# Table rows selected in chunks of four, table loads on two queues, fill products in TensorE's early steps, and W in 32 loads

**Profile.** How to read it: one execution, slowest core, us unless ns; L and a number is a source line. 1 busy time by engine, 2 the same in 40 slices (tenths; PEclk the granted TensorE clock), 3 DMA queues, 4 the chain that set the end, 5 groups by cost and what they waited for, 6 DMA issues and landing times.

```text
span 87.7 us, 1229 instructions; the slowest of 8 cores (85.8 to 87.7 us)
## 1 busy us (share of the span) xinstructions
PE 65.9 (75%) x270; PEld 32.0 (36%) x270; DVE 62.5 (71%) x89; ACT 47.1 (54%) x347; POOL 63.7 (73%) x95
## 2 busy tenths in 40 slices
PE   0276599631889997999737499987799279898981
PEld 0250334120322443383222133222643243882870
DVE  0240059997433879999999999999979969955011
ACT  0500000111222633599999999987989598771510
POOL 3379899899899899899820099999999999960000
PEclk9999999998555579999999999999999999888888
DMA  0629999999999999999710000000000000000000
GB/s 8 118 43 292 256 286 364 331 345 312 309 347 338 312 288 346 326 298 353 229 38 0 4 0 4 0 0 0 0 0 0 0 11 0 0 0 0 0 0 0
DMA packets 5525, 12.19 MB, mean 139 GB/s; under 512 B 1791, under 2 KB 2432, under 8 KB 5518
## 3 DMA queue, kind: packets, MB, share of 16 engines
q1 hardware_dynamic: 3854, 11.25, 40.6%
q0 software_dynamic: 832, 0.85, 4.3%
q10 hardware_dynamic: 832, 0.01, 0.5%
HBM read 12.12 MB, written 0.00 MB: 138 GB/s over the span
## 4 chain that ended last, share of the span: by engine, by line
DVE 27%; PE 25%; POOL 20%; issue 10%; DMA 8%; ACT 5%; SPq 2%; DVEq 0%; ACTq 0%
POOL prod L278 20%; DVE prod L399 15%; PE left L349 9%; DMA whole<-in_tbl 8%; PE left L316 5%; DVE rows L439 4%; DVE z L412 4%; DVE prod L435 3%; PE left L372 2%; PE turned L363 2%; PE left L329 2%; ACT prod L483 2%; PE turned L296 2%; ACT x_stat L474 2%; SPq L243 1%
## 5 line engine op out<-in xcount | busy, mean ns | idle before, releaser
L349 PE MATMUL left<-w,x_stat 64*128 64x512 f32 (+4 forms) x174 | 39.3, 542 | 4.8 <-DVE prod L399 3.1
L483 ACT ACTIVATE prod<-prod 128x64 f32<-128x64 f32 x160 | 38.7, 244 | 6.0 <-DVE prod L399 5.9
L399 DVE TENSOR_TENSOR prod<-left,rows 128x1024 f32<-128x1024 f32 (+3 forms) x36 | 37.0, 1037 | 6.3 <-PE left L349 6.3
L278 POOL TENSOR_TENSOR prod<-prod 128x384 f32<-128x384 f32 (+5 forms) x38 | 26.4, 716 | 7.6 <-DVE prod L399 6.1
L483 ACT ACTIVATION_READ_ACCUMULATOR prod<-prod 128x1 f32 x160 | 30.1, 188 | 0.0
L268 POOL DMA_INDIRECT rows<-in_tbl,ids_sb x26 | 24.9, 956 | 6.2 <-issue 4.4
L349 PEld LDWEIGHTS left<-w,x_stat 64*128 64x128 f32 x174 | 16.6, 200 | 19.7 <-DVE prod L399 11.9
L412 DVE TENSOR_REDUCE z<-prod 128x12 f32<-128x192 f32 (+9 forms) x36 | 17.5, 491 | 1.7 <-POOL prod L278 1.4
L474 ACT COPY x_stat<-turned 128x128 f32<-128x128 f32 x16 | 4.0, 254 | 22.7 <-PE turned L296 22.6
L267 POOL MEMSET pause<- 128x470 f32 x23 | 11.7, 507 | 0.0
L329 PE MATMUL left<-whole,hot 125*128 125x512 f32 x12 | 9.0, 904 | 2.2 <-DMA whole<-in_tbl 2.2
(11 more groups left out here) (29 smaller groups left out, 19.3 us busy)
## 6 DMA issues: line engine op xcount, KB each, us to landing
w<-in_W SPq DMA_DIRECT2D x8, 736.0 KB, 20.6
w<-in_W SPq DMA_DIRECT2D x2, 704.0 KB, 10.5
whole<-in_tbl SPq DMA_DIRECT2D x6, 224.0 KB
w<-in_W_top SPq DMA_DIRECT2D x1, 1024.0 KB, 31.4
w<-in_W_top SPq DMA_DIRECT2D x1, 512.0 KB, 28.3
w<-in_W SPq DMA_DIRECT2D x1, 448.0 KB, 7.7
rows<-in_tbl,ids_sb POOLq DMA_INDIRECT x26, 6.7
w<-in_W SPq DMA_DIRECT2D x1, 192.0 KB, 6.8
```

Source lines behind the costliest of these rows:

```text
L278: fold = nc.gpsimd.tensor_tensor(terms[:, :, :, 0:width], terms[:, :, :, 0:width], terms[:, :, :, width:2 * width], ALU.add)
L349: last = nc.tensor.matmul(left[:, s % RING, bank, k:k + count, :].rearrange("p n e -> p (n e)"), x, w[at, DIM * place:DIM * (place + count ...
L399: nc.vector.tensor_tensor(out.rearrange("p h n e -> p h (n e)"), factor.rearrange("p h n e -> p h (n e)"), fields.unsqueeze(1).broadcast_t ...
L483: last = nc.scalar.activation(terms, terms, ACT.Copy, accum_out=z[:, col:col + 1])
```

**Timings so far.**

| what | value |
| --- | --- |
| time, median of 3 runs | 89.14 us (88.31 to 90.26) |
| profiled execution: time, and span of its slowest core | 89.55 us, 87.7 us |
| busy: PE, DVE, ACT, POOL | 75%, 71%, 54%, 73% |
| share of the chain of waits: DVE, PE, POOL, DMA | 27%, 25%, 20%, 8% |
| granted TensorE clock, 10 to 14 us, 14 to 24, 24 to 32, 32 to 40 | 1.00, 0.87, 0.53, 1.00 |
| PE busy in the same stretches | 4.00, 5.61, 7.50, 7.39 us |
| DVE busy in the same stretches | 2.09, 8.16, 4.17, 8.00 us |

**Reference program.**

```python
e = stack([tbl_f[ids[:, f]] for f in range(32)], axis=1)       # 1024 x 32 x 64
i, j = triu_indices(32, k=1)                                   # 496 pairs
left = einsum('bpd,pde->bpe', e[:, i], W)                      # W: 496 x 64 x 64
z = sum(left * e[:, j], axis=-1)                               # 1024 x 496
h = concatenate([z, dense_ctx], axis=1)                        # 1024 x 512
h = maximum(h @ W_top1 + b_top1, 0)                            # 512
h = maximum(h @ W_top2 + b_top2, 0)                            # 256
y = h @ W_top3                                                 # 1024 x 1
```

**Change tried.** A chunk now has four rows and each of the 125 partitions holds two chunks ("groups"), so that a table's selection is two one-hot products of 256 columns that add up in one bank. The picked chunk has half the width; VectorE multiplies it with the mask and adds its halves twice, in place of a multiply and a reduction. The one-hots are made in three pairs in place of four and two, and the third pair's spread lies in a bank of `left`. The last 13 partitions of each table are loaded by ScalarE's queue. TensorE does one product of 512 columns whose result nobody reads ahead of the selection, and one in the first step of each of the blocks 13 to 9. W comes in 32 loads, of 6 places and then of 8 (the last has 2).

```diff
-CHUNK, CHUNKS = 8, 125
-SHIFT = 3
+CHUNK, CHUNKS, SHIFT = 4, 250, 2
+GROUPS = 2
+HOLDERS = CHUNKS // GROUPS
 SPLIT = 112
-SPREAD_FIRST = 4
+FILL_BLOCKS = (13, 12, 11, 10, 9)
...
-W_FIRST, W_CHUNK = (6, 14, 22, 22), 23
+W_FIRST, W_CHUNK = (6,), 8
...
+FILL_STEPS = [first_step(m) for m in FILL_BLOCKS]
+
+
...
-        chunk_of = sb("chunk_of", [PART, 1])
+        chunk_of = sb("chunk_of", [PART, GROUPS])
         place_of = sb("place_of", [PART, CHUNK])
         mask = sb("mask", [PART, PICKED, CHUNK])
-        whole = sb("whole", [PART, PICKED, CHUNK * DIM])
-        hot = sb("hot", [PART, PICKED, ROWS])
+        whole = sb("whole", [PART, PICKED, GROUPS, CHUNK * DIM])
+        hot = sb("hot", [PART, PICKED, GROUPS, ROWS])
...
-        spread = [turned[0:CHUNKS, 0, :, :], turned[0:CHUNKS, 1, 0:PICKED - SPREAD_FIRST, :]]
+        last_bank = left[:, 2, 1, :, :].rearrange("p n e -> p (n e)").rearrange("p (n b) -> p n b", b=ROWS)
+        spread = [bank[0:HOLDERS, 0:2, :] for bank in (turned[:, 0, :, :], turned[:, 1, :, :], last_bank)]
...
         whole_in = [sem(f"whole_in{n}") for n in range(PICKED)]
         spread_ready, hot_made, mask_made = sem("spread_ready"), sem("hot_made"), sem("mask_made")
-        found_ready, masked, picked = sem("found_ready"), sem("masked"), sem("picked")
+        found_ready, masked, halved_pick, picked = sem("found_ready"), sem("masked"), sem("halved_pick"), sem("picked")
...
+        def table(n):
+
+            return tables[FIRST_PICKED + n].rearrange("(r g q) d -> r g (q d)", g=GROUPS, q=CHUNK)
+
...
         def _(sp):
             sp.dma_start(ids_sb[:, :], ids).then_inc(ids_in, 16)
             for n in PICK_ORDER:
-                table = tables[FIRST_PICKED + n].rearrange("(r q) d -> r (q d)", q=CHUNK)
-                sp.dma_start(whole[0:SPLIT, n, :], table[0:SPLIT, :]).then_inc(whole_in[n], 16)
-                sp.dma_start(whole[SPLIT:CHUNKS, n, :], table[SPLIT:CHUNKS, :]).then_inc(whole_in[n], 16)
+                sp.dma_start(whole[0:SPLIT, n, :, :], table(n)[0:SPLIT, :, :]).then_inc(whole_in[n], 16)
             for n, (first, end) in enumerate(W_LOADS):
                 cols = slice(DIM * first, DIM * end)
                 sp.dma_start(w[:, cols], W[:, cols]).then_inc(w_in[n], 16)
...
             pool.wait_ge(ident_zeroed, 1)
             nc.gpsimd.affine_select(out=ident[:, :], in_=ident[:, :], compare_op=ALU.not_equal, fill=1.0,
                                     base=0, pattern=[[-1, PART]], channel_multiplier=1).then_inc(ident_made, 1)
-            nc.gpsimd.iota(chunk_of[:, :], pattern=[[0, 1]], base=0, channel_multiplier=1,
+            nc.gpsimd.iota(chunk_of[:, :], pattern=[[1, GROUPS]], base=0, channel_multiplier=GROUPS,
                            allow_small_or_imprecise_dtypes=True).then_inc(chunk_numbers, 1)
             nc.gpsimd.iota(place_of[:, :], pattern=[[1, CHUNK]], base=0, channel_multiplier=0,
                            allow_small_or_imprecise_dtypes=True).then_inc(place_numbers, 1)
...
+            def fill(bank):
+
+                nc.tensor.matmul(bank.rearrange("p n e -> p (n e)"), ident[:, :],
+                                 ident[:, :].unsqueeze(1).broadcast_to([PART, BANK // PART, PART]), start=True, stop=True)
+
             pe.wait_ge(ident_made, 1)
+            fill(left[:, 0, 0, :, :])
             pe.wait_ge(ids_cast, 1)
             for k, n in enumerate(PICK_ORDER):
-                nc.tensor.transpose(spread[k // SPREAD_FIRST][:, k % SPREAD_FIRST, :],
-                                    parts_f[:, 0, n:n + 1].broadcast_to([PART, CHUNKS]), ident[:, :]).then_inc(spread_ready, 1)
+                nc.tensor.transpose(spread[k // 2][:, k % 2, :], parts_f[:, 0, n:n + 1].broadcast_to([PART, HOLDERS]),
+                                    ident[:, :]).then_inc(spread_ready, 1)
             for k, n in enumerate(PICK_ORDER):
-                pe.wait_ge(hot_made, k // SPREAD_FIRST + 1)
+                pe.wait_ge(hot_made, k // 2 + 1)
                 pe.wait_ge(whole_in[n], 32)
-                nc.tensor.matmul(left[:, k // 2, k % 2, :, :].rearrange("p n e -> p (n e)"), hot[0:CHUNKS, k, :],
-                                 whole[0:CHUNKS, n, :], start=True, stop=True).then_inc(found_ready, 1)
+                for g in range(GROUPS):
+                    last = nc.tensor.matmul(left[:, k // 2, k % 2, 0:CHUNK, :].rearrange("p n e -> p (n e)"),
+                                            hot[0:HOLDERS, k, g, :], whole[0:HOLDERS, n, g, :],
+                                            start=(g == 0), stop=(g == GROUPS - 1))
+                last.then_inc(found_ready, 1)
...
             for s, step in enumerate(STEPS):
                 if s >= RING:
                     pe.wait_ge(prod_ready, s - RING + 1)
                 else:
                     pe.wait_ge(masked, s + 1)
+                if s in FILL_STEPS:
+                    fill(left[:, s % RING, 0, :, :])
                 for u, (at, what, which) in enumerate(TRANSPOSES):
                     if at == s:
                         (turn_fields if what == "x" else turn_tile)(which, u)
...
                                     place_of[:, :].unsqueeze(1).broadcast_to([PART, PICKED, CHUNK]),
                                     ALU.is_equal).then_inc(mask_made, 1)
             dve.wait_ge(chunk_numbers, 1)
-            for b, (first, end) in enumerate(((0, SPREAD_FIRST), (SPREAD_FIRST, PICKED))):
-                dve.wait_ge(spread_ready, end)
-                nc.vector.tensor_tensor(hot[0:CHUNKS, first:end, :], spread[b],
-                                        chunk_of[0:CHUNKS, :].unsqueeze(2).broadcast_to([CHUNKS, end - first, ROWS]),
+            for p in range(PICKED // 2):
+                dve.wait_ge(spread_ready, 2 * p + 2)
+                nc.vector.tensor_tensor(hot[0:HOLDERS, 2 * p:2 * p + 2, :, :],
+                                        spread[p].unsqueeze(2).broadcast_to([HOLDERS, 2, GROUPS, ROWS]),
+                                        chunk_of[0:HOLDERS, :].unsqueeze(1).unsqueeze(3).broadcast_to([HOLDERS, 2, GROUPS, ROWS]),
                                         ALU.is_equal).then_inc(hot_made, 1)
             dve.wait_ge(mask_made, 1)
             for p, n in enumerate(PICK_ORDER[::2]):
                 dve.wait_ge(found_ready, 2 * p + 2)
-                terms = prod[:, PROD_RING - 1 - p, :, :, :]
-                nc.vector.tensor_tensor(terms, left[:, p, :, :, :],
+                terms = prod[:, PROD_RING - 1 - p, :, 0:CHUNK, :]
+                nc.vector.tensor_tensor(terms, left[:, p, :, 0:CHUNK, :],
                                         mask[:, n:n + 2, :].unsqueeze(3).broadcast_to([PART, 2, CHUNK, DIM]),
                                         ALU.mult).then_inc(masked, 1)
                 dve.wait_ge(masked, p + 1)
-                nc.vector.tensor_reduce(rows[:, FIRST_PICKED + n:FIRST_PICKED + n + 2, :],
-                                        terms.rearrange("p f q d -> p f d q"), AXIS.X, ALU.add).then_inc(picked, 1)
+                nc.vector.tensor_tensor(terms[:, :, 0:2, :], terms[:, :, 0:2, :], terms[:, :, 2:4, :],
+                                        ALU.add).then_inc(halved_pick, 1)
+                dve.wait_ge(halved_pick, p + 1)
+                nc.vector.tensor_tensor(rows[:, FIRST_PICKED + n:FIRST_PICKED + n + 2, :], terms[:, :, 0, :],
+                                        terms[:, :, 1, :], ALU.add).then_inc(picked, 1)
...
             for s in range(NSTEPS):
...
         @block.scalar
         def _(act):
+            for n in PICK_ORDER:
+                act.dma_start(whole[SPLIT:HOLDERS, n, :, :], table(n)[SPLIT:HOLDERS, :, :]).then_inc(whole_in[n], 16)
             act.dma_start(b1[:, :], b_top1).then_inc(b1_in, 16)
             act.dma_start(z[:, PAIRS:FEATURES], dense).then_inc(dense_in, 16)
             with nc.allow_non_contiguous_dma(reason="a bias and a column, 1 KB each"):
```

More of the change, by code:

```diff
@@ L173, in sem @@
             return ctx.enter_context(nc.semaphore(name))
-        assert all(tables[f].shape[0] == CHUNK * CHUNKS for f in range(FIRST_PICKED, FIELDS)) and CHUNK == 1 << SHIFT
+        assert all(tables[f].shape[0] == CHUNK * CHUNKS for f in range(FIRST_PICKED, FIELDS)) and CHUNK == 4 == 1 << SHIFT
         ids_sb = sb("ids_sb", [PART, FIELDS], INT32)
```

**After the run.** The kernel now needs 5.9% less time.

The changed kernel takes 83.55 us (median of 4 runs, 83.06 to 84.13) against 88.97 us for the kernel before beside it: a ratio of 0.9406, with a 95% interval of 0.9335 to 0.9478, or 5.4 us less. The profiled execution's slowest core, core 2, spans 82.1 us in place of 87.7.

The account below looks back on a forecast made before the run. VectorE's selection bounds until about 21.2 us, TensorE to 31, GpSimd's folds from 50.46 for some 18 us. Block 5 comes 4 to 8 us earlier, gain capped at 6.1; 5.1 taken off 89.1 gives 84.0 us, range 82.2 to 87.2.

Parts of the forecast that it names:

- The selection's size: VectorE's selection: about 1.4 us a pair in place of 3.1, ending 3.6 us earlier, up to 7 us if tables and clock quicken.
- The cap: GpSimd's folds: they can't start before its gathers end at 44.4 us, so the gain is at most 6.1 us.
- The fills: Steps of blocks 13 to 9: a fill costs about what the better clock gives back, perhaps 0 to 1.5 us.
- The way to the other side: TensorE: clock stays near half, five fills of about 1.0 us each eat the selection's 3.6 us, for about 90.5 us.

**Why the prediction was right.**

**The main cause.** VectorE's selection of the table rows became shorter, 1.47 us for a pair of tables in place of 3.13. That brought block 5 forward, the first block whose products GpSimd folds (adds up in part before VectorE sums them), and with it the folds, until these met the end of GpSimd's own gathers. In the changed kernel the folds start at 44.33 us, right behind the last gather, in place of 50.46 us after 6.09 us of idle time. With the selection in chunks of four alone, and neither the fills (the products whose result nobody reads) nor the new loads, the kernel took 84.29 us against 89.05 us: 4.8 of the change's 5.4 us.

**The selection's size** was forecast as about 1.4 us a pair, its end 3.6 us earlier or up to 7 us. It ended 6.8 us earlier (21.15 to 14.32 us). The upper end came about under the condition that the forecast had set for it, tables that come sooner: the second table's products began at 6.81 us in place of 9.70, and VectorE's first multiply at 8.05 us in place of 11.88. TensorE then ran 20 products of half width in 4.99 us, where before ten of full width took 6.91 us, and the last table ended the selection, where the prediction had TensorE end it.

**The cap** was the step that set the number: the prediction held that GpSimd can't fold before its gathers end at 44.4 us, so that at most 6.1 us can be gained. VectorE was ready at 42.99 us and the folds began at 44.33. Two runs show that the gathers' end binds: six memsets of 2.65 us together ahead of the folds made the changed kernel 86.57 us, 3.0 us more, and three timing memsets fewer among the gathers made it 82.74 us, 0.8 us less, with GpSimd idle again in three of eight cores (by the ratios 0.9264 and 0.9406, whose intervals just touch). The 5.1 us that were forecast were chosen between half of the cap and the cap, not added up, so that they came within 0.3 us of the measured 5.4 is in part luck.

The measured gain is less than the cap. In the profiled slowest core the folds began 6.13 us earlier and were the chain for 18.3 us as before, but what follows them took 19.4 us in place of 18.9. TensorE's granted clock was 0.67 there from 65 to 72 us, and sixteen products lie on the chain with 5.63 us. The eight cores bear that out: from the folds' start to the end 36.7 us passed in the three cores with a clock of 1.00 in that stretch, 37.0 or 37.1 us in the four with 0.76 to 0.83, and 37.8 us in this one.

**The fills** were forecast to cost about what the better clock returns, 0 to 1.5 us in all. From the transpose of block 13 to VectorE's first multiply of block 10 the kernel before took 10.1 us (21.25 to 31.33) and the changed one 9.0 us (14.99 to 23.94), three fills of 1.05 us on the chain included: 1.1 us back. From the selection's end to block 5's first product it is less, 28.7 us in place of 29.2 in the slowest cores. The changed kernel without its fills took 28.2 to 28.4 us there in five cores and 30.0 to 33.9 us in three, where TensorE fell to a lower clock. So the fills return about what they cost in a typical core, as forecast; what they do beyond that, and the prediction did not have, is to keep single cores from falling behind.

**The steps behind the selection.** What a shorter selection does to them without any fill the prediction left out, and it was much. With the selection alone the selection ended 3.8 us sooner on the average of the cores, but block 5 came 6.3 us sooner, since five of eight cores held a clock of 1.00 and passed those steps in 25.7 us. In the changed kernel block 5 came 6.6 us sooner, hardly more, though the selection ended 6.1 us sooner: there the fills lie on TensorE's chain with 1.05 us each.

**The way to the other side** was that the clock stays at half and the fills, at about 1.0 us each, eat the gain. It is real, though not in this kernel, and its price was too low by half: with the fills alone in the kernel before the time rose to 91.78 us against 89.05 us, and a fill at half clock lay on the chain with 2.00 us. I had halved a step's 2.08 us for four products; but those have 64 rows each, and a fill's two products of 128 rows and the same 512 columns cost as much as all four. In the full change all eight cores held a clock of 1.00 from 14 to 24 us and a fill cost 1.05 us. The Trainium skill's "TensorE: Matmul & The Clock Gate", in "What's actually happening", knows two clock levels, 1.2 and 2.4 GHz; the trace agrees, 2.00 against 1.05 us for the same fill.

**What the other parts gave.** The whole change (0.9406) and the selection alone (0.9477) overlap in their intervals. With the gathers' end moved forward, 82.74 us against 83.90 us, the fills and loads show about 1.2 us. The loads can't be credited by themselves: the whole change without its fills took 86.35 us, and in each of its four executions one or two cores spanned 84.0 to 85.3 us while the others ended by 82.7 us; in the one that was profiled these cores had fallen to half clock until about 39 us. With the new loads the tables came sooner: from 4 to 6 us a core moved 192 GB/s on the average of the eight in the changed kernel and 215 without its fills, 92 in the kernel before and 91 with the selection alone. VectorE's first multiply began at 7.7 to 9.7 us, and at 8.4 to 9.6 without the fills, against 10.2 to 11.9 before and 9.6 to 11.5 with the selection alone. "DMA: Bandwidth & Descriptors" in the Trainium skill, section "Issuing engines are not separate DMA queues", says that a second issuing engine saves issue time only. This trace shows more: the second table's loads were issued by 2.09 us in place of 2.90, 0.8 us sooner, and its products began 2.9 us sooner. Whether the second queue did that or the 32 loads of W isn't shown, for neither was tried alone.

**What to carry to other kernels.**

Before costing a faster stage, look for the engine that idles behind it and ask what else it waits for: its own earlier work, here the end of GpSimd's gathers, is the cap on the gain, and can be read off the profile to a tenth of a microsecond. When a cap hides the difference between two variants, move the cap a little and time both again. Work that only keeps a clock up has to be priced at the low clock, for that is what it costs wherever the clock hasn't risen yet. And look at every core before judging such work: it may give the typical core nothing and still keep back the late one that sets the time.

**What was not expected of the hardware.**

- The same six fills came out differently behind the two selections. Behind the short one the clock was 1.00 in all eight cores from 14 to 32 us and a fill took 1.05 us. Behind the long one it was lower in seven of eight cores, and in the slowest two fills took 2.00 us each and only the one after them 1.05 us; in the eighth core it stayed at 1.00. What made the difference isn't shown: from 14 to 24 us TensorE was busy 6.82 us in that slowest core, 6.69 us in the core that stayed at 1.00 and 8.69 us in the changed kernel.
- A shorter selection can help the clock without any fill, but does not always. With the selection alone, five of eight cores held 1.00 from 14 to 24 us, where no core of the kernel before had more than 0.87. In the changed kernel without its fills, whose selection ended 2.0 us sooner still on the average, one of eight did, and six had 0.66 or 0.67.
- Summing four rows by two additions of 0.42 and 0.29 us cost 0.71 us. The reduction that they replaced, over eight rows with the summed index 64 elements apart, took 1.88 us for 1024 elements, more than the 1.21 us of the multiply over as many.
- The slowest core sets the time, and the clock falls in single cores: in the one execution profiled without the fills, six of eight cores spanned 80.9 to 82.3 us, as with them (80.6 to 82.1 us), and two 84.4 and 85.3 us. In its other three executions it was one core each, at 84.0 to 84.9 us.
